# A two-layer attention kernel on 8 cores: side-by-side last key tile, more queries through DRAM, keys folded into Wq, new order

## The chip, the cores and the metric

The kernel runs on one Trainium2 chip, as the same program on 8 cores. Each core takes one batch element of x (256 x 160) and its 1601 context tokens of width 96; weights are the same for all. No core talks to another. The metric is the device time of one execution in microseconds, that of the slowest core.

## What is computed

Two attention layers, one after the other, on `x` (S = 256 rows, D = 160):

```
# layer 0: 20 heads of 8, two sets of 16 tokens, gated by a sigmoid each
q = x @ w_q.T
z = gate_a * attend(q, k_anat, v_anat) + gate_d * attend(q, k_dis, v_dis)
h = z @ w_out.T + b_out + x
# layer 1: 8 heads of 20
enc, ca = ctx[:1597], ctx[1597:]                # 1597 keys and 4 more tokens
hs = mha(h @ Wq, enc @ Wk, enc @ Wv)            # the large part: 8 x 256 x 1597 scores
ca_q1 = (ca.T @ Wq_ca)[indices]                 # 96 rows, repeated to 256
ca_hs1 = mha(ca_q1, h, h)
ca_hs2 = mha(ca_hs1 @ Wq, ca @ Wk_ca, ca @ Wv_ca)
out = (hs + ca_hs2) @ Wout + b_out + h
```

## The kernel before, in words

All engines follow one list of steps, `ORDER` (read by `plan()`, L103): each engine runs, in that order, the steps of its own dictionary `do`, and waits on semaphores for the others. An engine never overtakes a step of its own that waits. SyncE (SP) has no part in the list: its block is a fixed sequence of DMA issues with waits between them.

**Scores to float32 accuracy in bfloat16.** Queries and keys of layer 1 are split into three bfloat16 parts (`qp`, `kp`); six products of parts are stacked along the contraction, so a head of 20 becomes 122 rows (`KR`: 2 rows for the maximum and 6 x 20). `ka` and `qa` hold these stacks. The key stack `ka` is filled by DMA from `kp`: SP's `move` (L348) issues 12 transfers for heads 0 and 1, then 6 for heads 2 to 5. Heads 6 and 7 go through the DRAM scratch `kscr3`. The query stack `qa` is filled in two ways. Heads 0 to 3 by TensorE: step `place` multiplies the parts with a selection matrix `sel` (`place:0` and `place:1` for heads 0 and 1, a query half each, `place:2` for heads 2 and 3), and ScalarE copies the result into `qa`. Heads 4 to 7 by SP: once both halves are split (`q3_ready`), it stores `qp` into the DRAM scratch `qscr` (L375), waits for that, and loads six stacks back (L380, `qa_loaded`).

**The large attention** works in four pairs of heads. `max:n` (32 steps, 8 for each pair: two key halves, two query halves, two heads) computes scores with queries in the partitions into the banks `sx`, and VectorE takes their maxima (L1017). The first step of pair 1 is `max:8`, of pair 2 `max:16`. `max_rows:p` puts a pair's maxima into rows 0 and 1 of `qa`. `scores:p:t` computes transposed scores of key tile t (13 tiles of 128 keys, the last with 61), into two `ring` banks; ScalarE takes the exponential (`pr`, L782). `values:p:i` multiplies two tiles with `v`, into `U`. `collect`, `turn_z`, `join`, `last` and `project` end the pairs. Matmuls with 32 output rows are issued in fours (`mm4`) on four column groups of the array, which run side by side.

**The context branch** has the steps `caq`, `ca_scores`, `ca_turn`, `ca_first` (result `c1T`), `ca_second` (c1T times Wq, result `c2T`), `ca_scores2` (times the keys `k2b`), `ca_repeat`. The `ring` steps (`USES`) also compute keys, values, and `vw`, the context values times Wout.

The waits ahead of a `max` step are written in `max_scores` (L565). Before the change pair 1 asks for the placed queries of heads 2 and 3 and for its keys, and pair 2 for the loaded stacks:

```
elif n == SLOTS:
    pe.wait_ge(qa_ready, 3)
    pe.wait_ge(ka_loaded[1], 16 * TERMS)
elif n == 2 * SLOTS:
    pe.wait_ge(qa_loaded, 16 * TERMS)
    pe.wait_ge(qa_zeroed, 1)
```

## Time and profile before

| | us |
|---|---|
| median of 3 runs (lowest, highest) | 83.56 (83.32, 85.49) |
| the profiled execution | 83.54 |
| its span, slowest core (core 5) | 81.8 |
| spans of all cores | 80.7 to 81.8 |
| busy PE, DVE, ACT, POOL | 76.1, 54.1, 54.4, 19.1 |

The span is the time from the first to the last instruction of a core; the execution's time lies 1.74 us above it. PE is TensorE's matrix work, PEld its weight loads, DVE VectorE, ACT ScalarE, POOL GpSimd, SP SyncE. "SPq" is SyncE issuing a DMA; the time beside it is that of issuing, not of the transfer. A matmul's recorded duration includes its way through the array, so the distance between the starts of two groups says what a group costs, and its duration does not. A float32 matmul has two records, a bfloat16 one has one.

### The profile page before, as it was taken

The numbers are of one execution on the slowest core, as the hardware profiler recorded it, in microseconds if no ns is written. First come the engines' busy times: TensorE is split into PE (matmuls) and PEld (weight loads), VectorE is DVE, ScalarE is ACT, GpSimd is POOL, SyncE is SP. The second block draws the span as 40 slices with busy tenths as digits, with TensorE's granted clock in tenths as the row PEclk, the third lists the DMA queues.
The fourth block names the chain that finished last, engine by engine and source line by source line (L and its number), as shares of the span: only waits on it lengthen the run. The fifth ranks groups of instructions, "written<-read, shape, count | busy, mean of one in ns | idle before, by whom it ended". The sixth has DMA issues, their size and how long they took to land.

```text
span 81.8 us, 3388 instructions; the slowest of 8 cores (80.7 to 81.8 us)
## 1 busy us (share of the span) xinstructions
PE 76.1 (93%) x1445; PEld 54.9 (67%) x1445; DVE 54.1 (66%) x111; ACT 54.4 (67%) x118; POOL 19.1 (23%) x36
## 2 busy tenths in 40 slices
PE   6989997999999899999999998999999999999930
PEld 2359674699766565756686775877667776879810
DVE  0015899997539999979786778489998950102080
ACT  0701297696822447539998797499999989999400
POOL 7244899309350001273800000000000000000000
PEclk9999999999999999999999999999999999999999
DMA  0799985953236668602453640000000000000002
GB/s 6 99 216 210 181 292 74 330 159 99 64 94 175 152 157 187 151 26 79 93 144 91 172 115 6 8 0 8 0 0 8 0 8 0 8 0 8 0 16 68
DMA packets 5556, 7.17 MB, mean 88 GB/s; under 512 B 978, under 2 KB 4422, under 8 KB 5542
## 3 DMA queue, kind: packets, MB, share of 16 engines
q1 hardware_dynamic: 5062, 6.68, 32.1%
...
q8 instruction: 11, 0.18, 0.9%
q14 instruction: 3, 0.02, 0.1%
HBM read 3.86 MB, written 0.74 MB: 56 GB/s over the span
## 4 chain that ended last, share of the span: by engine, by line
PE 76%; DVE 13%; DMA 5%; issue 2%; ACTq 0%; DVEq 0%
PE sx L400 21%; PE U L400 18%; PE ring L400 18%; PE M L400 14%; DMA wk<-w 5%; DVE e L932 3%; PE U L410 3%; DVE mx L1017 2%; DVE o L1084 2%; PE sx L410 1%; DVE kr L932 1%; DVE m0x L952 1%; DVE d L962 1%; DVE hT L986 1%; DVE qp L932 1%
## 5 line engine op out<-in xcount | busy, mean ns | idle before, releaser
L1017 DVE TENSOR_REDUCE mx<-sx 128x1 f32<-128x800 f32 (+1 forms) x32 | 30.3, 982 | 4.1 <-PE sx L400 4.0
L782 ACT ACTIVATE pr<-ring 128x512 f32<-128x512 f32 (+1 forms) x46 | 26.2, 598 | 3.5 <-PE ring L400 2.5
L400 PE MATMUL ring<-qa,ka 122*32 122x256 bf16 (+1 forms) x352 | 19.6, 273 | 0.2
L400 PE MATMUL sx<-ka,qa 122*32 122x400 bf16 (+1 forms) x256 | 17.1, 334 | 0.0
L400 PE MATMUL U<-pr,v 128*32 128x256 f32 (+1 forms) x208 | 16.7, 355 | 0.4 <-issue 0.4
L400 PEld LDWEIGHTS ring<-qa,ka 122*32 122x32 bf16 (+1 forms) x352 | 10.7, 95 | 5.2 <-ACT pr L782 1.6
L400 PEld LDWEIGHTS sx<-ka,qa 122*32 122x32 bf16 x256 | 7.3, 96 | 2.6 <-issue 0.8
L400 PEld LDWEIGHTS U<-pr,v 128*32 128x32 f32 x208 | 7.7, 110 | 1.4 <-issue 0.8
L1127 POOL TENSOR_TENSOR kp<-kr,kp 128x400 bf16<-128x400 f32 x4 | 4.5, 1152 | 3.3 <-ACT kp L782 3.3
L782 ACT ACTIVATE pc<-M,cm 128x256 f32<-128x256 f32 x6 | 2.8, 470 | 3.6 <-DVE cm L1035 3.6
L400 PE MATMUL M<-const-bfloat16-1.0 128*128 128x512 bf16 (+1 forms) x11 | 4.1, 420 | 0.0
L400 PE MATMUL ring<-cT,wk 96*128 96x400 f32 (+1 forms) x16 | 4.1, 505 | 0.0
L400 PE MATMUL U<-const-bfloat16-1.0 128*128 128x512 bf16 x6 | 3.2, 538 | 0.8 <-PEq L1255 0.8
L1127 POOL TENSOR_TENSOR pc<-pc,crec 128x512 f32<-128x512 f32 x3 | 3.1, 1040 | 3.2 <-DVE crec L1040 3.2
L1089 DVE TENSOR_REDUCE sev<-cT 96x1 f32<-96x16 f32 x1 | 0.2, 166 | 5.2 <-DMA wk<-w 5.2
L782 ACT ACTIVATE pr<-sx 128x512 f32<-128x512 f32 x6 | 3.5, 608 | 0.0
L1062 DVE RECIPROCAL rec<-M 128x4 f32<-128x4 f32 x3 | 0.5, 177 | 4.5 <-PE M L400 4.5
L782 ACT ACTIVATE qa<-M 2x512 bf16<-2x512 f32 (+1 forms) x5 | 2.7, 543 | 1.0 <-PE M L400 0.9
L400 PE MATMUL M<-hT,caqb 128*32 128x256 f32 x48 | 3.2, 382 | 0.0
L782 ACT ACTIVATE e<-e 128x320 f32<-128x320 f32 (+1 forms) x3 | 1.7, 557 | 2.2 <-DVE e L932 2.1
L400 PE MATMUL sx<-pr,v 128*32 128x128 f32 x52 | 3.1, 274 | 0.0
L782 ACT ACT_TABLE_LOAD x1 | 1.3, 1283 | 2.6 <-issue 2.6
...
## 6 DMA issues: line engine op xcount, KB each, us to landing
...
```

The lines of the kernel that those rows point to most:

```text
L400: return nc.tensor.matmul(o, lhs, rhs, start=start, stop=stop)
L410: return nc.tensor.transpose(o, i, ident)
L782: return nc.scalar.activation(o, i, func, **kw)
L932: return nc.vector.tensor_tensor(o, a, b, op)
L952: nc.vector.reduce_max(m0x[:, t, g], groups(bank), AX.X).then_inc(m0_ready, 1)
L962: nc.vector.reduce_sum(d0[:, t, g], groups(e0[:, t, w]), AX.X).then_inc(d0_summed, 1)
L986: last = nc.vector.scalar_tensor_tensor(out=hT[:, g, qt[t]], in0=h_bank[t][:, g * P:(g + 1) * P], scalar=E("b0p")[:, g:g + 1], in1=hT[:, g ...
L1017: nc.vector.tensor_reduce(mx[:, p, half, 2 * t + h % 2:2 * t + h % 2 + 1], both, AX.XY, ALU.max)\
L1062: nc.vector.reciprocal(rec[:, p], o[:, :, :, D1]).then_inc(rec_ready, 1)
L1084: nc.vector.scalar_tensor_tensor(out=o1[:, t, :], in0=project_bank(t, j)[:, HP * (1 - j):HP * (1 - j) + D], scalar=rec[:, FIRST, t, j:j + ...
L1089: nc.vector.reduce_sum(sev[:, :], cT[:, 0:T0], AX.X).then_inc(sev_ready, 1)
L1127: return nc.gpsimd.tensor_tensor(o, a, b, op)
```

## The change

- **Last key tile.** Its 61 keys (padded to 64 columns with zeros) are taken once for each query half, into rows 0 to 63 and 64 to 127 of one bank; the exponential is 128 x 256 where it was 61 x 512, and `v` has one tile more, so that each half of the rows meets its own query half.
- **Queries of heads 2 and 3** go through `qscr` like those of heads 4 to 7. `place:2` is gone. SP stores both groups of `qp` (two transfers) and loads six heads back in each of six transfers. `max:8` waits for `qa_loaded`.
- **Context keys folded into Wq.** The ring step `vw` also computes `kw`, Wq transposed (a new load `wqt`, 256 KB) times `k2b`; `ca_second` is gone and `ca_scores2` multiplies `c1T` with `kw`. The scale moves into the exponential. The ring steps `caq` and `cak` are issued in pieces of 32 rows.
- **First loads swapped.** ScalarE issues the token weights before the 32 token columns. One of 12 warming matmuls goes.
- **New order** of the steps.

```diff
-NCTX = NKEY + NCA
...
 LAST = NKEY - (KT - 1) * P
 CH, NCH = 400, 4
 KW = CH * NCH
+NCTX = KW + NCA
+HK = 64
...
-WARM = 12
+WARM = 11
...
-kb tokens busy:2 queries0:0 token_values exp0:0 gl scores0:0 gate_exp busy:3 ring:k:0 exp0:1 gz max0:0
...
+kb tokens gz rest:0 busy:2 queries0:0 busy:3 ring:k:0 max0:0 max0:1 sub0:0 sub0:1 gl exp0:0 scores0:0 exp0:1
...
+split:1 ring:caq:0 ring:k:4 max:2 max:3 rest:4 place:1 turn_h ca_scores:0 max:4 ca_weigh:0 second_part:4 max:5
+ring:v:3 ring:v:4 ca_scores:1 max:6 max:7 ca_weigh:1 ca_turn:0 ca_scores:2 ring:cak:0 max:8 max:9 ca_weigh:2
+ring:vw:0 max_rows:0 max:10 max:11 scores:0:0 scores:0:1 ca_turn:1 max:12 max:13 scores:0:2 scores:0:3 ca_turn:2
...
+        wqt = sb("wqt", [P, G, G, P])
...
-        vw = sb("vw", [P, D])
+        vwk = sb("vwk", [P, D + G * H1 * NCA])
+        vw, kw = vwk[:, 0:D], vwk[:, D:].rearrange("p (a n) -> p a n", a=G)
...
-        qscr = nc.dram_tensor("qscr", (3, HG, PAD, S), bf16).ap()
+        qscr = nc.dram_tensor("qscr", (3, H1, PAD, S), bf16).ap()
...
-        PLACES = ((U, 256, (0, 1), qt[0]), (M, 256, (0, 1), qt[1]), (U, 0, (2, 3), slice(0, S)))
+        PLACES = ((U, 256, (0, 1), qt[0]), (M, 256, (0, 1), qt[1]))
...
-            sp.wait_ge(ones_set, 1)
+            sp.wait_ge(ones_set, 2)
...
+            sp.dma_start(wqt[:, :, :, :], wqtw).then_inc(wqt_loaded, 16)
...
-            sp.dma_start(qscr.rearrange("a h r n -> (h r) a n"), qp[:, :, 1, :]).then_inc(qscr_done, 16)
-            sp.wait_ge(qscr_done, 16)
+            for g in range(G):
+                sp.dma_start(qscr[:, g * HG:(g + 1) * HG].rearrange("a h r n -> (h r) a n"), qp[:, :, g, :]).then_inc(qscr_done, 16)
+            sp.wait_ge(qscr_done, 16 * G)
             on_its_own(sp)
             for t in range(TERMS):
                 rows = slice(MR + t * D1, MR + (t + 1) * D1)
-                sp.dma_start(qa[rows, HG:H1, :], qscr[PARTS_Q[t]].rearrange("h r n -> r h n")[0:D1])\
+                sp.dma_start(qa[rows, HP:H1, :], qscr[PARTS_Q[t], HP:].rearrange("h r n -> r h n")[0:D1])\
                   .then_inc(qa_loaded, 16)
...
-                for t in range(3 * i, min(3 * i + 3, KT)):
-                    rows = P if t < KT - 1 else LAST
-                    last = mm(bank[0:rows, t % 3 * D:(t % 3 + 1) * D], cT[:, t * P:t * P + rows], wk1[:, OW1["wv1"]])
+                for t in range(3 * i, min(3 * i + 3, KT - 1)):
+                    last = mm(bank[:, t % 3 * D:(t % 3 + 1) * D], cT[:, t * P:(t + 1) * P], wk1[:, OW1["wv1"]])
+                if i == KT // 3:
+
+                    for q in range(QT):
+                        last = mm(bank[q * HK:(q + 1) * HK, 0:D], cT[:, (KT - 1) * P:KW], wk1[:, OW1["wv1"]])
...
-                        last = mm(bank[:, g * NC2:(g + 1) * NC2], wqca[:, g * P:(g + 1) * P], can[:, :])
+                        last = mm4(bank[:, g * NC2:(g + 1) * NC2], wqca[:, g * P:(g + 1) * P], can[:, :])
...
-                            last = mm(bank[:, (G * i + g) * NCA:(G * i + g + 1) * NCA],
+                            last = mm4(bank[:, (G * i + g) * NCA:(G * i + g + 1) * NCA],
...
+                    pe.wait_ge(wqt_loaded, 16)
+                    for a in range(G):
+                        for g in range(G):
+                            at = D + (a * G + g) * HG * NCA
+                            last = mm4(bank[:, at:at + HG * NCA], wqt[:, g, a, :], k2b[:, g].rearrange("p h t -> p (h t)"))
...
                 elif n == SLOTS // 2:
                     pe.wait_ge(qa_ready, 2)
                 elif n == SLOTS:
-                    pe.wait_ge(qa_ready, 3)
                     pe.wait_ge(ka_loaded[1], 16 * TERMS)
-                elif n == 2 * SLOTS:
                     pe.wait_ge(qa_loaded, 16 * TERMS)
                     pe.wait_ge(qa_zeroed, 1)
...
-                rows = P if t < KT - 1 else LAST
                 for i in range(HP):
-                    last = mm4(score_bank(n)[0:rows, i * S:(i + 1) * S], ka[:, HP * p + i, t * P:t * P + rows],
-                              qa[:, HP * p + i, :])
+                    if t < KT - 1:
+                        last = mm4(score_bank(n)[:, i * S:(i + 1) * S], ka[:, HP * p + i, t * P:(t + 1) * P], qa[:, HP * p + i, :])
+                    else:
+
+                        for q in range(QT):
+                            last = mm4(score_bank(n)[q * HK:(q + 1) * HK, i * P:(i + 1) * P], ka[:, HP * p + i, t * P:KW],
+                                       qa[:, HP * p + i, qt[q]])
                 last.then_inc(st_full, 1)
...
-                            at = (HP * j + t % 2) * PAD
-                            last = mm(bank[at:at + PAD, :], v[:, t, HP * p + j, :],
-                                      pr[:, (p * KT + t) % NP, j * S + cols.start:j * S + cols.stop], t < 2, t >= KT - 2)
+                            for k in range(1 if t < KT - 1 else QT):
+
+                                at = (HP * j + (t % 2 if t < KT - 1 else k)) * PAD
+                                o = bank[at:at + PAD, :] if t < KT - 1 else bank[at:at + PAD, qt[k]]
+                                w = slice(j * S + cols.start, j * S + cols.stop) if t < KT - 1 else slice(j * P, (j + 1) * P)
+                                last = mm(o, v[:, t + k, HP * p + j, :], pr[:, (p * KT + t) % NP, w], t < 2, t == KT - 1)
                 last.then_inc(pv_done, 1)
...
-            def ca_second():
-
+            def ca_scores2():
                 pe.wait_ge(c1_read, 1)
-                pe.wait_ge(*m_free("ca_second"))
-                for g in range(G):
-                    for a in range(G):
-                        last = mm4(M[:, g * NC2:(g + 1) * NC2], wq[:, a, g, :], c1T[:, a, :], a == 0, a == G - 1)
-                last.then_inc(c2_full, 1)
-
-            def ca_scores2():
-                pe.wait_ge(c2_read, 1)
+                pe.wait_ge(vw_read, 1)
                 pe.wait_ge(*m_free("ca_scores2"))
-                for g in range(G):
-                    last = mm(M[0:NC2, g * HG * NCA:(g + 1) * HG * NCA], c2T[:, g, :],
-                              k2b[:, g, :, :].rearrange("p h t -> p (h t)"))
+                for a in range(G):
+                    last = mm4(M[0:NC2, 0:H1 * NCA], c1T[:, a, :], kw[:, a, :], a == 0, a == G - 1)
                 last.then_inc(sc_full, 1)
...
-                rows = P if t < KT - 1 else LAST
-                f(pr[0:rows, n % NP, :], score_bank(n)[0:rows, :], ACT.Exp).then_inc(exp_done, 1)
+                w = HP * S if t < KT - 1 else HP * P
+                f(pr[:, n % NP, 0:w], score_bank(n)[:, 0:w], ACT.Exp).then_inc(exp_done, 1)
...
-            def ca_second():
-                act.wait_ge(c2_full, 1)
-                f(c2T[:, :, :].rearrange("p g c -> p (g c)"), M[:, 0:G * NC2], scale=SC1).then_inc(c2_read, 1)
-
             def ca_exp2():
                 act.wait_ge(sc_read, 1)
-                f(p2[:, :, :], p2[:, :, :], ACT.Exp).then_inc(sc_exp, 1)
+                f(p2[:, :, :], p2[:, :, :], ACT.Exp, scale=SC1).then_inc(sc_exp, 1)
...
+            act.dma_start(wk0[:, :], w0).then_inc(tok_loaded, 16)
             act.dma_start(cT[:, 0:SETS * T0], ctx_t[:, 0:SETS * T0]).then_inc(tok_loaded, 16)
-            act.dma_start(wk0[:, :], w0).then_inc(tok_loaded, 16)
...
-            nc.gpsimd.memset(ones[:, :], 1.0).then_inc(ones_set, 1)
+            nc.gpsimd.memset(ones[:, 0:NKEY], 1.0).then_inc(ones_set, 1)
+            nc.gpsimd.memset(ones[:, NKEY:], 0.0).then_inc(ones_set, 1)
...
-            nc.gpsimd.memset(qa[0:MR, HG:H1, :], 0.0).then_inc(qa_zeroed, 1)
+            nc.gpsimd.memset(qa[0:MR, HP:H1, :], 0.0).then_inc(qa_zeroed, 1)
...
-            nc.gpsimd.memset(v[:, KT - 1, :, 0:D1 + 1], 0.0).then_inc(v_padded, 1)
+            nc.gpsimd.memset(v[:, KT - 1:, :, 0:D1 + 1], 0.0).then_inc(v_padded, 1)
             pool.wait_ge(v_padded, 3)
-            nc.gpsimd.memset(v[0:LAST, KT - 1, :, D1:D1 + 1], 1.0).then_inc(v_padded, 1)
+            for q in range(QT):
+                nc.gpsimd.memset(v[q * HK:q * HK + LAST, KT - 1 + q, :, D1:D1 + 1], 1.0).then_inc(v_padded, 1)
+            pool.wait_ge(v_padded, 5)
...
```

TensorE around the first `max` step of pair 1 (`sx<-ka,qa`), with the semaphores that each piece waits for. Before, from the third `ca_scores` on:

```order
L400 MATMUL M<-hT,caqb 32x256 [waits cs_exp]
L400 MATMUL M<-hT,caqb 32x256 x7
L400 MATMUL sx<-ka,qa 32x400 [waits sx_read,ka_loaded1,qa_ready]
L400 MATMUL sx<-ka,qa 32x400 x7
L400 MATMUL sx<-ka,qa 32x400 [waits sx_read]
L400 MATMUL sx<-ka,qa 32x400 x7
L410 MATMUL U<-em,pc 128x128 [waits hn_ready,pc_ready]
L410 MATMUL U<-em,pc 128x128 x3
L400 MATMUL ring<-lt,v2b 32x160 [waits late_loaded,kv2_ready,v_read]
L400 MATMUL ring<-lt,v2b 32x160 x7
L400 MATMUL sx<-ka,qa 32x399 [waits sx_read]
L400 MATMUL sx<-ka,qa 32x399 x7
```

Now, from `ca_turn:0` on:

```order
L415 MATMUL U<-em,pc 128x128 [waits hn_ready,pc_ready]
L415 MATMUL U<-em,pc 128x128 x3
L405 MATMUL M<-hT,caqb 32x256 [waits cs_exp]
L405 MATMUL M<-hT,caqb 32x256 x7
L405 MATMUL ring<-cT,wca 32x4 [waits ca_loaded,ctx_loaded3,v_read]
L405 MATMUL ring<-cT,wca 32x4 x15
L405 MATMUL sx<-ka,qa 32x400 [waits qa_zeroed,sx_read,qa_loaded,ka_loaded1]
L405 MATMUL sx<-ka,qa 32x400 x7
L405 MATMUL sx<-ka,qa 32x400 [waits sx_read]
L405 MATMUL sx<-ka,qa 32x400 x7
L405 MATMUL ring<-lt,v2b 32x160 [waits late_loaded,kv2_ready,v_read]
L405 MATMUL ring<-lt,v2b 32x160 x7
```

The first piece of `max:8` now names `qa_loaded` among its waits; `ca_turn:0` (`U<-em,pc`) stands ahead of it, and `ring:vw` (`ring<-lt,v2b`) and all that follows stays behind it.

SP's queue, from the last load of weights to the stacks of queries. Before:

```order
L345 DMA lt<-late 128x1004
L354 DMA ka<-kp 20x2x800 [waits k1_ready]
L354 DMA ka<-kp 20x2x800 x2
L354 DMA ka<-kp 20x2x800 [waits k2_ready]
L354 DMA ka<-kp 20x2x800
L354 DMA ka<-kp 20x2x800 [waits ksp_ready]
L354 DMA ka<-kp 20x2x800 [waits k1_ready]
...
L354 DMA ka<-kp 20x4x1600 [waits ksp_ready]
L375 DMA qscr<-qp 128x3x256 [waits q3_ready]
L380 DMA qa<-qscr 20x4x256 [waits qscr_done]
L380 DMA qa<-qscr 20x4x256 x5
```

Now:

```order
L348 DMA lt<-late 128x1004
L349 DMA wqt<-wqtw 128x512
L358 DMA ka<-kp 20x2x800 [waits k1_ready]
L358 DMA ka<-kp 20x2x800 x2
...
L358 DMA ka<-kp 20x4x1600 [waits ksp_ready]
L380 DMA qscr<-qp 128x3x256 [waits q3_ready]
L380 DMA qscr<-qp 128x3x256
L385 DMA qa<-qscr 20x6x256 [waits qscr_done]
L385 DMA qa<-qscr 20x6x256 x5
```

The load of `wqt` stands ahead of the 18 moves `ka<-kp`, the store `qscr<-qp` is doubled, and the six loads carry 20x6x256 where they carried 20x4x256. The place of the stores behind the 18 moves is the same.

## Rows read from the trace of the kernel before

**Rows 1.** The page: busy us of each engine, share of the span, instructions.

```profile
PE 76.1 (93%) x1445; PEld 54.9 (67%) x1445; DVE 54.1 (66%) x111; ACT 54.4 (67%) x118; POOL 19.1 (23%) x36
```

**Rows 2.** Windows of the span: busy us and instructions per engine, clock, DMA, GB/s.

```profile
35.67:45.00 9.33, 9.24 (x233) 6.58 (x233) 7.51 (x10) 7.80 (x18) 3.59 (x5) 1.00 0.36 90
45.00:55.00 10.00, 9.61 (x221) 7.28 (x223) 7.51 (x15) 7.93 (x17) 0.00 (x0) 1.00 0.22 61
...
65.00:78.00 13.00, 12.97 (x384) 10.55 (x378) 2.92 (x11) 10.99 (x23) 0.00 (x0) 1.00 0.02 4
```

**Rows 3.** Timeline of SP's queue, whole span: start, us of issuing, line, transfer.

```profile
...
12.12 0.42 SPq L345 DMA_DIRECT2D lt<-late  x1
12.66 16.35 SPq L354 DMA_DIRECT2D ka<-kp  x18
29.13 0.97 SPq L375 DMA_DIRECT2D qscr<-qp  x1
36.09 2.69 SPq L380 DMA_DIRECT2D qa<-qscr  x6
39.30 2.09 SPq L386 DMA_DIRECT2D kscr<-kpr  x4
...
```

**Rows 4.** Waits of SP's queue: what it waited for, us, times, longest.

```profile
SPq L260 <- DMA qscr<-qp: 5.9, 1, 5.9
SPq L260 <- DMA kscr<-kpr: 1.5, 1, 1.5
```

**Rows 5.** DMA issues: size, median us from issue to landing.

```profile
qscr<-qp SPq DMA_DIRECT2D x1, 192.0 KB, 6.9
out<-o SPq DMA_DIRECT2D x2, 80.0 KB, 1.6
```

**Rows 6.** The page: DMA traffic in 40 slices of 2.05 us.

```profile
GB/s 6 99 216 210 181 292 74 330 159 99 64 94 175 152 157 187 151 26 79 93 144 91 172 115 6 8 0 8 0 0 8 0 8 0 8 0 8 0 16 68
```

**Rows 7.** Timeline, all engines, around the place of `max:8`.

```profile
27.70 0.83 PE L400 MATMUL U<-qp,sel 128*32 128x256 bf16 x24
...
35.67 0.86 PE L400 MATMUL sx<-ka,qa 122*32 122x400 bf16 x16
...
36.47 0.66 PE L410 MATMUL U<-em,pc 128*128 128x128 f32 x4
```

**Rows 8.** Timeline, all engines, second cross attention.

```profile
43.57 0.84 PE L400 MATMUL M<-c1T,wq 128*32 128x96 f32 x32
44.23 0.52 PE L400 MATMUL sx<-ka,qa 122*32 122x399 bf16 x8
...
45.48 0.51 PE L400 MATMUL M<-k2b,c2T 128*96 128x16 f32 x4
```

**Rows 9.** The chain that ended last, in order of time: start, us, what.

```profile
60.74 0.22 PE ring L400 x8
60.96 0.43 PE U L400 x8
...
66.01 0.15 PE M L400 x16
```

**Rows 10.** ScalarE's groups by form: busy us, mean ns.

```profile
L782 ACT ACTIVATE pr<-ring 61x512 f32<-61x512 f32 x4 | 2.4, 588 | 0.1
L782 ACT ACTIVATE us<-U 128x256 f32<-128x256 f32 x3 | 1.1, 382 | 0.0
```

**Rows 11.** Timeline of the start, and the last slow and first fast filling matmuls.

```profile
0.74 0.39 ACTq L909 DMA_DIRECT2D cT<-ctx_t  x1
...
0.78 0.58 PE L400 MATMUL U<-const-bfloat16-1.0 128*128 128x512 bf16 x1 [0.78 <-PEq L1255]
...
3.72 0.41 PE L400 MATMUL M<-const-bfloat16-1.0 128*128 128x512 bf16 x1
...
3.96 0.38 PE L400 MATMUL U<-const-bfloat16-1.0 128*128 128x512 bf16 x1
...
4.18 0.38 PE L400 MATMUL M<-const-bfloat16-1.0 128*128 128x512 bf16 x1
```

More of the change, by code:

```diff
@@ L80 @@
 ORDER = """
-kb tokens busy:2 queries0:0 token_values exp0:0 gl scores0:0 gate_exp busy:3 ring:k:0 exp0:1 gz max0:0
-queries0:1 sub0:0 second_part:0 max0:1 sub0:1 sum0:0 rest:0 ring:k:1 sum0:1 ring:k:2 second_part:1 scores0:1
-invert0:0 invert0:1 weigh0:0 turn0:0:0 rest:1 weigh0:1 turn0:0:1 ring:k:3 values0:0 exp0:2 gate vb max0:2
-early_v:0 second_part:2 second_part:3 sub0:2 rest:2 rest:3 project0:0 sum0:2 early_v:1 early_v:2 residual0:0
-invert0:2 queries:0 turn0:1:0 weigh0:2 turn0:1:1 ring:caq:0 values0:1 split:0 place:0 project0:1 residual0:1
@@ L86 @@
-max:0 max:1 queries:1 split:1 ring:k:4 max:2 max:3 place:1 place:2 rest:4 ca_scores:0 max:4 max:5 ring:v:3
-second_part:4 max:6 ca_scores:1 max:7 ca_weigh:0 ring:v:4 ring:cak:0 turn_h ca_weigh:1 ca_scores:2 max:8 max:9
-ca_weigh:2 ca_turn:0 ring:vw:0 max:10 max_rows:0 ca_turn:1 max:11 scores:0:0 scores:0:1 ca_turn:2 scores:0:2
-max:12 max:13 scores:0:3 values:0:0 scores:0:4 ca_first scores:0:5 max:14 scores:0:6 ca_second max:15 scores:0:7
-scores:0:8 ca_scores2 scores:0:9 values:0:1 scores:0:10 max:16 max_rows:1 max:17 scores:0:11 ca_exp2 scores:0:12
@@ L96 @@
[L96 to L99 removed]
+kb tokens gz rest:0 busy:2 queries0:0 busy:3 ring:k:0 max0:0 max0:1 sub0:0 sub0:1 gl exp0:0 scores0:0 exp0:1
+gate_exp sum0:0 sum0:1 invert0:0 invert0:1 queries0:1 ring:k:1 ring:k:2 weigh0:0 token_values second_part:0
@@ new lines @@
+weigh0:1 scores0:1 rest:1 turn0:0:0 turn0:0:1 gate vb max0:2 second_part:1 sub0:2 rest:2 rest:3 sum0:2 ring:k:3
+residual0:0 invert0:2 values0:0 exp0:2 second_part:2 early_v:0 project0:0 early_v:1 second_part:3 early_v:2
+weigh0:2 queries:0 split:0 turn0:1:0 turn0:1:1 values0:1 residual0:1 place:0 project0:1 max:0 max:1 queries:1
+split:1 ring:caq:0 ring:k:4 max:2 max:3 rest:4 place:1 turn_h ca_scores:0 max:4 ca_weigh:0 second_part:4 max:5
+ring:v:3 ring:v:4 ca_scores:1 max:6 max:7 ca_weigh:1 ca_turn:0 ca_scores:2 ring:cak:0 max:8 max:9 ca_weigh:2
@@ new lines @@
+ring:vw:0 max_rows:0 max:10 max:11 scores:0:0 scores:0:1 ca_turn:1 max:12 max:13 scores:0:2 scores:0:3 ca_turn:2
+max:14 scores:0:4 scores:0:5 max:15 ca_first scores:0:6 scores:0:7 values:0:0 ca_scores2 max:16 scores:0:8
+scores:0:9 values:0:1 max_rows:1 max:17 scores:0:10 scores:0:11 max:18 ca_exp2 values:0:2 scores:0:12 values:0:3
+ca_weigh2 scores:1:0 max:19 scores:1:1 max:20 scores:1:2 values:0:4 scores:1:3 ca_repeat scores:1:4 max:21
+scores:1:5 values:0:5 values:0:6 max:22 scores:1:6 max:23 scores:1:7 values:1:0 collect:0 scores:1:8 max:24
@@ new lines @@
+scores:1:9 values:1:1 scores:1:10 values:1:2 scores:1:11 max:25 max_rows:2 max:26 scores:1:12 values:1:3
+scores:2:0 max:27 scores:2:1 scores:2:2 max:28 scores:2:3 max:29 scores:2:4 values:1:4 scores:2:5 max:30
+scores:2:6 values:1:5 values:1:6 scores:2:7 max:31 scores:2:8 values:2:0 scores:2:9 collect:1 scores:2:10
+values:2:1 scores:2:11 max_rows:3 values:2:2 scores:2:12 values:2:3 scores:3:0 scores:3:1 scores:3:2 values:2:4
+values:2:5 values:2:6 scores:3:3 scores:3:4 scores:3:5 scores:3:6 collect:2 values:3:0 values:3:1 scores:3:7
@@ L100 @@
+turn_z values:3:2 scores:3:8 scores:3:9 scores:3:10 scores:3:11 join scores:3:12 values:3:3 values:3:4 last:0
+last:1 project:0 project:1
 """
@@ L106, in plan, with program @@
     return [(s[0], tuple(int(a) if a.isdigit() else a for a in s[1:])) for s in steps]
-def program(nc, x_t, x_e, ctx_t, ca_n, early, late, w0, wv0w, w1, wcaw, wq0w, wo0w, wo0bw, wqw, wqcaw, out):
+def program(nc, x_t, x_e, ctx_t, ca_n, early, late, w0, wv0w, w1, wcaw, wq0w, wo0w, wo0bw, wqw, wqtw, wqcaw, out):
     fp32, bf16 = mybir.dt.float32, mybir.dt.bfloat16
@@ L182, in program @@
         pcT = sb("pcT", [P, QT, CT * P])
-        c1T, c2T = sb("c1T", [P, G, NC2]), sb("c2T", [P, G, NC2])
+        c1T = sb("c1T", [P, G, NC2])
         p2w = sb("p2w", [NC2, P])
@@ L1238 @@
     wo0 = cols(t(L0_xattn_w_out))
+    wq = cols(rows(L1_xattn_Wq)).reshape(P, G, G, P)
     repeat = np.linspace(0, NC2 - 1, S).astype(np.int64)
```

65 lines of the change are left out of this document (33 added, 32 removed).

## The prediction

> **What bounds the kernel now.** I read the page first: TensorE has work in 93% of the span, no other engine has more than 67% [rows 1]. The windows say the same for the long middle and the end: 9.24 of 9.33 us, 9.61 of 10, 12.97 of 13 [rows 2]. VectorE is the next in the middle (7.51 of 9.33 and of 10.00 us) and nearly free at the end. So work taken from TensorE shortens the kernel, if nothing that TensorE waits for comes later than now. Since it runs its list in order, one late operand stops all that stands behind it. So the second reading is of what comes by DMA and when it is asked for: the timeline of SP's queue [rows 3] and its waits [rows 4]. SP issues without a pause from the last load of weights, through the 18 moves of keys (12.66 to 29.0), to the store of the queries at 29.13. There it waits 5.9 us for the store to land, and issues the six loads of `qa` from 36.09 to 38.8. Nothing in the trace shows a wait of TensorE for them, as they are asked for only at pair 2. The third reading is the place where the change asks for them: `max:8` starts at 35.67 [rows 7], **before SP has issued even the first of these loads**.
>
> **The gate at `max:8`.** Everything ahead of it on TensorE can at best be early; everything behind it starts from the moment in which the six loads have landed. So the sum has two parts, the moment of landing and what is left from there on.
>
> The landing, term by term:
> - The first load of `qa` is issued at 36.09 now [rows 3].
> - The load of `wqt` stands ahead of the moves. SP is limited by issuing there, so it moves all behind it. The load of `late`, also over 128 rows, takes 0.42 us and the next issue starts 0.54 after it [rows 3]: +0.5.
> - The second store of queries. Its issue is 0.97 us [rows 3]. Its data are 192 KB more; at the 150 to 190 GB/s that the slices around 24 to 35 us show [rows 6] they take 1.0 to 1.3 us. From below: nothing, if the first store's 6.9 us [rows 5] were all waiting behind the moves, and the second one's data ran beside it. From above: 2.0, issue and data one after the other. I take +1.2, since both stores are on the queue that is still draining the moves, so data add up but issuing is hidden.
> - The six loads take 2.69 us to issue [rows 3] with 80 pieces of 512 bytes each, and now have 120. From below 2.69, from above 1.5 times that, 4.0. The store with 384 pieces takes 0.97 and the weights with 128 rows 0.42 [rows 3], so more pieces cost little: I take 3.0.
> - From the last issue's end to landing: the scratch of keys takes 1.5 us [rows 4], an output transfer 1.6 us from its issue's start [rows 5], about 1.1 from its end. I take 1.5.
>
> 36.09 + 0.5 + 1.2 + 3.0 + 1.5 = **42.3 us**, with ends at 40.3 (36.09 + 0.4 + 0 + 2.69 + 1.1) and 44.1 (36.09 + 0.5 + 2.0 + 4.0 + 1.5).
>
> In words of the Trainium skill, "DMA: Bandwidth & Descriptors", section "Anatomy of one DMA", a transfer has a fixed part of about 2.0 us, most of it the receipt of the last write, and it is heaviest where the target is the HBM. By that figure for the last term the sum would be 42.8, an estimate from that page; the 1.5 us of the trace stands in mine.
>
> What is left behind the gate. Now it is 81.8 - 35.67 = 46.1 us. From this go:
> - **Last key tile, scores.** Eight matmuls of 256 columns cost 0.22 us in the chain [rows 9]; eight of 128 columns half: 0.11, in each of 4 pairs: -0.44.
> - **Last key tile, values.** Four matmuls of 256 columns in float32 (8 records), side by side, cost 0.43 [rows 9]. The last tile has only two, on half of the column groups, and takes the same 0.43. Now four of 128 columns fill all groups: 0.21. Three pairs save 0.21 each, and the last pair (two halves of 128 columns, now twice 64) as much in all: -0.84.
> - **Its exponential**: 588 ns, and a 128x256 copy of ScalarE 382 ns [rows 10]. Three of four are hidden under TensorE, the last stands in the end's chain: -0.2.
> - **`ca_second`**: its group starts at 43.57 and the next at 44.23 [rows 8]: -0.66. ScalarE's copy of `c2T` was hidden beside scores. `ca_scores2` (45.48, 0.51 [rows 8]) drops from 96-wide weights to 32-wide ones: about -0.2, at least 0. The new `kw`, 32 short records, is priced by 16 records of 42 columns in 0.15 us [rows 9]: +0.3; `vwk` on ScalarE is 64 columns longer, hidden.
> - **`ca_turn:0`** stood behind `max:8` (36.47, 0.66 [rows 7]) and now stands ahead of it: -0.66.
>
> 46.1 - 0.44 - 0.84 - 0.2 - 0.66 - 0.2 + 0.3 - 0.66 = **43.4 us**.
>
> **Hidden, all of it ahead of the gate:** `place:2` (24 matmuls of 256 columns at 27.70 [rows 7], at 0.22 us for eight 0.66), the swapped first loads (the first issue of ScalarE takes 0.39 us [rows 11], which the token weights no longer wait for), one filling matmul, the smaller `caq` and `cak`, and the delays too: GpSimd's longer fills, `caq` later in the order, the turned `h`. TensorE comes to `max:8` at about 35.67 - 0.4 - 0.66 + 0.66 = 35.3, with 7.0 us to wait. If that cover were gone, the two would give 1.1 us. Behind the gate VectorE has its 24 maxima left as now, and room for them. The key stack for pair 3 is issued by SP behind the loads, some 4 us later than the 42.97 at which the keys' scratch has landed now (39.30 + 2.09 and 1.5 more [rows 3, 4]), while pair 3 is asked for some 15 us behind the gate: no wait.
>
> **The pace after the wait.** The start shows what an idle TensorE costs: the eight filling matmuls of 512 columns that start at 0.78 to 3.72 stand 0.42 us apart, the pace of 1.2 GHz; 3.96 and 4.18 are 0.22 apart, that of 2.4 [rows 11]. (The windows print a clock of 1.00 from the first microsecond on, so it is the distance that speaks.) Half pace for 2.94 us loses 1.5 us. Whether 7 us in the middle do the same, no row shows: the bounds are 0 and 1.5, and I take 1.5, since the only idle stretch in the trace is followed by it. The Trainium skill, "TensorE: Matmul & The Clock Gate", section "Loop structure matters more than you think", says that matmuls which wait long for a DMA start again at the low clock; by it 1.5 is right, without it the sum is 1.5 lower.
>
> **Sum.** 42.3 + 43.4 + 1.5 = 87.2 us of span. The profiled execution is 1.74 us longer than its span (83.54 against 81.8): **88.9 us**. It stands at 83.54 to the median of 83.56, so nothing is to be shifted. That is 6% slower.
>
> **The rivals.**
> - *Same gate, no slow pace*: 87.4.
> - *Short gate*: all terms of the landing at their lower end, full pace: 40.3 + 43.4 + 1.74 = 85.4. For it: the 6.9 us of the store are mostly waiting. Against it: two stores and larger loads at no cost.
> - *Long gate*: 44.1, and slow pace: 90.7. The same comes out (90.2) if the half tiles don't run side by side and the 1.28 us are not saved.
> - *The other side, faster*: the store's wait is due to the backlog of moves, and that is gone. SP then has its two issues from 29.6, lands them by 31.7 to 33.1, and the six loads by 35.5 to 37.6; the gate costs TensorE little or nothing: 35.5 + 43.4 + 1.74 = 80.7, up to 82.7. Below a landing of 36.7 us this makes the kernel over 2% faster. Against it: the moves are the same, issued from the same queue in the same order, only 0.5 us later, and DMA moves 150 to 190 GB/s until the store lands [rows 6].
>
> **How the numbers follow.** Gate with slow pace 0.52, without 0.20, short gate 0.08, long gate 0.15, other side 0.05. The forecast is the likeliest, 88.9. The range 86.0 to 90.7 leaves out the other side, the short gate and a rest beyond the long one, some 0.18. A measurement here tells 2% from no change, that is 81.9 and 85.2: slower 0.90; within 0.06 (half of the other side and part of the short gate); faster 0.04.
>
> **What would show it.** In the profile after, TensorE stands idle for about 7 us ahead of the first `sx<-ka,qa` of pair 1, ended by a DMA of `qa` (40 to 44 us), VectorE and ScalarE idle beside it; SP's queue shows two stores from about 29.6 and six loads from about 37.8. Behind it groups of 8 scores matmuls stand 0.43 us apart for some 3 us, then 0.22. No `c1T,wq` group; last-tile scores of 0.11, and an exponential below 0.4. The prediction is wrong if loads of `qa` are issued before 35 us, if TensorE reaches `max:8` later than they land, or if the rest behind the gate is not near 43 to 45 us.

## The result, and the profile after

The changed kernel takes **89.36 us** (median of 4 runs, 89.25 to 89.61); the kernel before, on the same chip, 83.44 us. The ratio is 1.073, with a 95% interval of 1.069 to 1.078: **7% slower**, where 88.9 us was predicted. (Some executions were disturbed and ran some per cent longer; the medians below count them, the ratios leave them out.)

The page of the changed kernel: the span of the slowest core, busy us of each engine, some of the rows of 40 slices of the span (2.18 us each), and the shares of the chain of work that ended last.

```profile
span 87.3 us, 3503 instructions; the slowest of 8 cores (85.5 to 87.3 us)
PE 76.0 (87%) x1502; PEld 54.1 (62%) x1502; DVE 53.8 (62%) x111; ACT 52.1 (60%) x117; POOL 19.7 (23%) x38
PE   6999999998998997600999999999999999999930
DVE  0004799996299998900548797997999971010280
PEclk9999999999999999998555999999999999999999
PE 59%; SPq 18%; DMA 10%; DVE 4%; issue 3%; ACT 2%; DVEq 0%
```

TensorE is busy for as long as before (76.0 us, 76.1 in [rows 1]), yet its share has fallen from 93% to 87%: the time was added as idleness. The slices show where: in the 18th and 19th TensorE has nothing, VectorE has nothing either, and the clock of the 20th to 22nd is half. The chain names the cause: 18% is SP's queue and 10% DMA.

SP's queue in the changed kernel (start, us of issuing, line, transfer), to be held against [rows 3]:

```profile
11.90 0.42 SPq L349 DMA_DIRECT2D wqt<-wqtw  x1
13.17 16.38 SPq L358 DMA_DIRECT2D ka<-kp  x18
29.67 2.48 SPq L380 DMA_DIRECT2D qscr<-qp  x2
37.18 2.72 SPq L385 DMA_DIRECT2D qa<-qscr  x6
```

The two stores are issued from 29.67, SP waits for them, and the six loads start at 37.18. TensorE's timeline on the same core, with the reduction of VectorE behind it (the bracket is the idle time ahead of a group and what ended it):

```profile
35.92 0.45 PE L405 MATMUL ring<-cT,wca 96*32 96x4 f32 x32
41.61 1.52 PE L405 MATMUL sx<-ka,qa 122*32 122x400 bf16 x16 [5.23 <-DMA qa<-qscr]
42.52 1.89 DVE L1031 TENSOR_REDUCE mx<-sx 128x1 f32<-128x800 f32 x2 [5.21 <-PE sx L405]
...
47.90 0.86 PE L405 MATMUL sx<-ka,qa 122*32 122x400 bf16 x16
```

`max:8` starts at 41.61, released by a load of `qa`, after 5.23 us in which TensorE had nothing; before it started at 35.67 without a wait [rows 7]. The same 16 matmuls take 1.52 us behind the wait, and 0.86 both in [rows 7] and six microseconds later. The windows (busy us and instructions per engine, clock, DMA share, GB/s) show for how long:

```profile
36.40:41.60 5.20, 0.00 (x0) 0.02 (x1) 0.90 (x5) 1.02 (x4) 1.04 (x1) 0.92 0.35 88
41.60:46.80 5.20, 5.19 (x100) 3.71 (x100) 3.04 (x5) 0.94 (x2) 2.00 (x3) 0.50 0.50 126
46.80:50.00 3.20, 3.20 (x53) 2.03 (x52) 2.33 (x3) 2.65 (x5) 0.00 (x0) 0.88 0.51 136
```

The granted clock is 0.50, 1.2 of 2.4 GHz, for all of the 5.2 us behind the wait, and is back at about 47.6. All eight cores have the gate: `max:8` starts at 40.5 to 41.6, after 4.1 to 5.4 us of waiting.

The end holds what the side-by-side tile saves:

```profile
80.45 0.29 PE L405 MATMUL ring<-qa,ka 122*32 122x128 bf16 x8
80.85 0.42 ACT L797 ACTIVATE pr<-ring 128x256 f32<-128x256 f32 x1
...
82.35 1.30 PE L405 MATMUL sx<-lt,us 128*32 128x162 f32 x32
```

The last exponential is 0.42 us where it was 0.588 [rows 10]. From `max:8` to `project` (`sx<-lt,us`, 76.99 before) there are 82.35 - 41.61 = 40.7 us; over the eight cores 39.7 to 40.7. Before, five cores have 40.1, core 2 40.4, core 4 40.7 and the profiled core 5 41.3. That five to six microseconds at half clock add so little says that the rest behind the gate has become cheaper.

### The profile page after: what moved, and what is told of

Read it like the earlier page. It is cut to its first block, busy times and chain, and to the rows that moved or that the text cites. A ratio compares the mean times of both kernels' runs of the same rounds, so it can differ in the third digit from the quotient of the medians.

```text
span 87.3 us, 3503 instructions; the slowest of 8 cores (85.5 to 87.3 us)
## 1 busy us (share of the span) xinstructions
PE 76.0 (87%) x1502; PEld 54.1 (62%) x1502; DVE 53.8 (62%) x111; ACT 52.1 (60%) x117; POOL 19.7 (23%) x38
## 4 chain that ended last, share of the span: by engine, by line
PE 59%; SPq 18%; DMA 10%; DVE 4%; issue 3%; ACT 2%; DVEq 0%
PE sx L405 19%; PE ring L405 15%; PE U L405 15%; SPq L358 14%; PE M L405 8%; DMA qscr<-qp 7%; DMA qa<-qscr 2%; SPq L385 2%; PE U L415 2%; DVE o L1098 1%; SPq L380 1%; DVE mx L1031 1%; ACT pT L797 1%; ACT pr L797 1%; ACT kp L797 0%
## 5 line engine op out<-in xcount | busy, mean ns | idle before, releaser
L797 ACT ACTIVATE pr<-ring 128x512 f32<-128x512 f32 (+1 forms) x46 | 25.0, 580 | 3.5 <-PE ring L405 3.0
L405 PE MATMUL sx<-ka,qa 122*32 122x400 bf16 (+1 forms) x256 | 17.4, 359 | 5.2 <-DMA qa<-qscr 5.2
L405 PE MATMUL ring<-qa,ka 122*32 122x256 bf16 (+1 forms) x368 | 17.5, 275 | 0.1
L405 PE MATMUL U<-pr,v 128*32 128x256 f32 (+2 forms) x224 | 14.0, 340 | 0.0
L405 PEld LDWEIGHTS ring<-qa,ka 122*32 122x32 bf16 x368 | 9.9, 98 | 5.5 <-ACT pr L797 2.4
L405 PEld LDWEIGHTS U<-pr,v 128*32 128x32 f32 x224 | 6.4, 110 | 1.0 <-ACT pr L797 0.2
L1141 POOL TENSOR_TENSOR kp<-kr,kp 128x400 bf16<-128x400 f32 x4 | 4.0, 989 | 2.7 <-ACT kp L797 2.6
L405 PE MATMUL U<-const-bfloat16-1.0 128*128 128x512 bf16 x6 | 3.8, 626 | 0.8 <-PEq L1275 0.8
L1141 POOL TENSOR_TENSOR caqb<-caq,em 128x384 f32<-128x384 f32 x2 | 1.9, 989 | 5.6 <-ACT caq L797 5.6
L797 ACT ACTIVATE q<-sx 80x256 f32<-80x256 f32 x2 | 0.7, 370 | 3.8 <-PE sx L405 3.8
```

What stands on the lines that cost most here:

```text
L405: return nc.tensor.matmul(o, lhs, rhs, start=start, stop=stop)
L797: return nc.scalar.activation(o, i, func, **kw)
L1141: return nc.gpsimd.tensor_tensor(o, a, b, op)
```

## The experiments

The theory behind them: the queries of heads 2 and 3, asked for by `max:8` and coming through DRAM, cost the time; they come late because the DMA engines have a backlog of key moves when the store is issued; the idle time then costs once more, by the clock. The rivals: another part of the change is slow; the loss is something that the idle time hides; the store is late because of SP's own queue. Each kernel starts from the changed kernel ("changed") or from the one before. Ratios are to the kernel before.

### The gate taken out, and the gate alone

**e1_gate_undone** is the changed kernel with the queries of heads 2 and 3 placed by TensorE as before.

```diff
-... rest:4 place:1 turn_h ...
+... rest:4 place:1 place:2 turn_h ...
-PLACES = ((U, 256, (0, 1), qt[0]), (M, 256, (0, 1), qt[1]))
+PLACES = ((U, 256, (0, 1), qt[0]), (M, 256, (0, 1), qt[1]), (U, 0, (2, 3), slice(0, S)))
-  (max:8)  pe.wait_ge(qa_loaded, 16 * TERMS)
+  (max:8)  pe.wait_ge(qa_ready, 3)      (qa_loaded at max:16; one store, loads of four heads)
```

> The changed kernel with the queries of heads 2 and 3 placed by TensorE again (place:2 behind place:1, one store of 192 KB, six loads of four heads, qa_loaded asked for at pair 2); all else of the change stays. Theory (the gate costs all of the loss): TensorE reaches max:8 at about 36.3 + 0.66 = 37.0 us without a wait, some 43.1 to 43.4 us follow at full pace, 1.9 outside the span: 82.0 to 82.3 us, 1 to 2% faster than the kernel before, and no half clock. Rival (the new order or the other parts cost time themselves): 85 us or more with no wait at max:8.

Measured: 84.14 us, ratio 1.012 (1.006 to 1.018). The gate and its clock are worth 89.36 - 84.14 = 5.2 us: most of the loss. But the rest of the change gives no gain, where 1.3 to 1.6 us were expected. Five rows tell why: of e1's core 6 two of TensorE's waits (what for, us, times, longest), the start of `max:8` and SP's two output transfers, and beside them those of the kernel before (core 5):

```profile
PE U L414 <- ACT qa L800: 0.8, 1, 0.8
PE U L414 <- POOL pc L1144: 0.5, 1, 0.5
37.64 0.86 PE L404 MATMUL sx<-ka,qa 122*32 122x400 bf16 x16
78.27 1.73 SPq L398 DMA_DIRECT2D out<-o  x2
...
78.73 1.34 SPq L394 DMA_DIRECT2D out<-o  x2
```

TensorE reaches `max:8` at 36.6 to 37.6 on the cores, where it was 35.3 to 36.2: in the middle of the cores 1.0 us later. The new order makes it wait for ScalarE's copy and for GpSimd's `pc`, and does `ca_turn:0` (0.66 us) ahead of `max:8`. From there to `project` it needs 38.9 us on all eight cores, where most had 40.1: of the 1.2 us saved behind the gate, 1.0 are lost ahead of it.

The rest of the loss stands at the very end. From `project` to the end of the span e1 takes 5.4 to 5.8 us, where the kernel before takes 4.7 to 4.8 and the changed kernel 4.8 to 5.0. SP issues the second output transfer 0.5 us behind VectorE's last result instead of 0.1, and it lands up to 0.3 us later after its issue. The profiles of e2, e6 and e9 have this **long tail** too (5.2 to 5.8 us), those of the other runs don't (4.7 to 5.2). No part of the change is common to the four; the cause was not found. With another 0.4 us outside the span (below) the tail makes up e1's 0.9 us. The changed kernel lacks the tail, so its gate is worth nearer 5.8 than 5.2 us, about all of the loss.

**e2_gate_alone** is the kernel before with the gate and nothing else: the queries of heads 2 and 3 through `qscr`, asked for at `max:8`.

```diff
-... place:1 place:2 rest:4 ...
+... place:1 rest:4 ...
-  sp.dma_start(qscr...(qp[:, :, 1, :]))
+  for g in range(G): sp.dma_start(qscr[..g..], qp[:, :, g, :])    (six heads in each load)
-  (max:8)  pe.wait_ge(qa_ready, 3)
+  (max:8)  pe.wait_ge(qa_loaded, 16 * TERMS)
```

> The kernel before with only the queries of heads 2 and 3 sent through DRAM (two stores, six loads of six heads, asked for at max:8, place:2 gone), its own order otherwise. Theory: the loads land at 41.0 to 41.6 us, TensorE waits some 6 us from 35.0 on, then 46.1 us of work as before and 2.3 for the half clock: 91.3 us (90.5 to 92). Rival (the wait only shows because the other parts made the kernel shorter ahead of it): 88 or less.

Measured: 91.77 us, 1.104 (1.096 to 1.111), as expected. SP's loads and the group behind them:

```profile
37.14 2.71 SPq L381 DMA_DIRECT2D qa<-qscr  x6
...
41.82 1.53 PE L401 MATMUL sx<-ka,qa 122*32 122x400 bf16 x16 [6.22 <-issue]
```

The gate is there, with the same half-pace 1.53, though the bracket says "issue" and no DMA: the label of a wait can fail where the time is right. The loads come as late as in the changed kernel (36.2 to 38.1 on the cores) with no `wqt` ahead of the moves. So the kernel with the gate alone is 91.8 - 83.3 = 8.5 us slower, of which 0.7 are the long tail: the gate costs some 7.8 us in the old order and 5.8 in the new one, whose later arrival it hides in part. From `max:8` to `project` it takes 41.9 to 42.9 us against 40.1: the half clock alone costs about 2 us here.

### The clock, apart from the wait

**e3_kept_busy** puts 23 more filling matmuls of 512 columns ahead of `max:8`, so that TensorE works while it waits. They write a free bank and compute nothing that is used.

```diff
-... ring:cak:0 max:8 ...
+... ring:cak:0 keep:23 max:8 ...
```

> The changed kernel with 23 matmuls of 512 columns on constants, whose results nobody reads, put ahead of max:8, into a bank that is free there: 23 x 0.22 = 5.0 us, so that TensorE is busy in most of the wait. Theory (the half clock behind the gate costs some 2.3 us on top of the wait): no granted clock of 0.50, max:8 starts at 41.6 as now, and the time is 87.0 us (86.6 to 87.6). Rival (behind the gate VectorE's maxima set the pace, the clock costs nothing): 89.0 or more, with the clock at 1.00.

Measured: 88.18 us, 1.059 (1.051 to 1.067). Core 5:

```profile
35.43 5.20 PE L405 MATMUL U<-const-bfloat16-1.0 128*128 128x512 bf16 x23
41.16 0.86 PE L405 MATMUL sx<-ka,qa 122*32 122x400 bf16 x16 [0.52 <-issue]
```

The matmuls of `max:8` take 0.86 again, and the clock is 0.993 to 1.0 on all cores. So idleness had lowered it. The gate stays where it is (40.5 to 42.0 on seven cores), since the queries are no earlier. From `max:8` to `project` all eight cores need 38.5 us, where the changed kernel has 40.5 in the middle: **the half clock costs 2.0 us**. On core 4 of the changed kernel, where the clock is back 2.8 us behind `max:8` and not 5.0 to 6.0, the same stage takes 39.7, 1.2 us more. The median time shows 1.2 of the 2.0: it is that of the slowest core, and in the profiled execution that was core 1, whose first load was issued only at 38.95.

### Why the queries land late

**e4_store_on_act** has the same two stores, issued by ScalarE instead of SP, right behind its copy of `place:1`; SP only waits for them.

```diff
-  sp.dma_start(qscr[..g..], qp[:, :, g, :]).then_inc(qscr_done, 16)
+  (ScalarE, behind the copy of place:1)
+  act.wait_ge(q3_ready, QT)
+  act.dma_start(qscr[..g..], qp[:, :, g, :]).then_inc(qscr_done, 16)
```

> The changed kernel with the two stores of queries issued by ScalarE, behind its copy of place:1 (about 29 us), in place of SP behind its 18 moves; the loads stay on SP, and wait as now. Theory A (the store waits in its own queue behind the moves' data): the stores land at about 33, the loads are issued from then and land at 37.5, the wait at max:8 falls to 1 us or less, full clock: 82.5 to 84.5 us. Rival B (the moves fill the DMA engines, so that a store lands at 36 to 37 from whichever queue): wait and half clock stay, 88 to 89.5 us.

Measured: 88.77 us, 1.068 (1.061 to 1.075). The stores are issued from 27.4 to 28.2, 0.8 to 2.1 us earlier than in the changed kernel. The first load of `qa` starts at 34.96 to 36.90, in the middle of the cores only 0.5 us earlier, and TensorE waits 4.6 to 5.5. So the place behind the 18 moves in SP's queue is not what delays the stores, or only by some tenths. The DMA packets in the trace show what does: on core 5 the stores' 512-byte pieces are under way from 28.5 to 35.8 us, beside the moves' 3200-byte pieces, the last of which end at 35.0. They share the engines with the moves from whichever queue they are asked.

**e11_store_before_last_move** issues the stores one key move earlier: the last `move` follows behind them.

```diff
-  for a in range(3): move(a, 4, ...)
+  for a in range(2): move(a, 4, ...)
   (two stores of qp)
+  move(2, 4, ...)
   sp.wait_ge(qscr_done, 16 * G)
```

> The changed kernel with SP's stores of the queries ahead of the last of the six 250 KB moves of keys, not behind it. Theory (the store lands when the moves' data ahead of it are through, some 1.3 us for 250 KB): the first load of qa is issued 1.0 to 1.5 us earlier, max:8 starts at 39.5 to 40 where it started at 40.5 to 41.6, and the time is 88.1 to 88.5. Rival (all six moves are under way together and share the engines, so the store lands when all are through): no gain, 89.2 or more, since the moved transfer only comes later.

Measured: 88.86 us, 1.066 (1.059 to 1.072): between the two expectations. Core 7, the slowest, shows SP's queue with the move behind the stores:

```profile
28.75 2.67 SPq L380 DMA_DIRECT2D qscr<-qp  x2
31.54 0.78 SPq L358 DMA_DIRECT2D ka<-kp  x1
37.30 2.72 SPq L386 DMA_DIRECT2D qa<-qscr  x6
```

Here the loads are as late as ever; on the other cores they start at 34.5 to 36.4, on five of them 1.2 to 2.0 us earlier than on the same core of the changed kernel. A move behind the store helps these five; the time, that of the slowest core, is 0.5 us less. By what rule the engines divide their time between transfers that are under way was not settled.

### The other parts, one by one

**e5_tile_alone** (before, with only the side-by-side last tile):

```diff
-  mm4(score_bank(n)[0:LAST, ...], ka[.., last tile], qa[:, head, :])
+  for q in range(QT): mm4(score_bank(n)[q * HK:(q + 1) * HK, ...], ka[.., last tile], qa[:, head, qt[q]])
```

> The kernel before with only the last key tile taken for both query halves side by side. Theory (the terms of the sum): 4 x 0.11 of scores, 0.84 of values and 0.2 of the last exponential, 1.5 us less: 81.9 us against 83.4. Rival (the half tiles don't run beside each other, or the last tile of a pair waits for its exponential anyway): 83.0 or more.

Measured: 83.63 us as the median of 10 runs, ratio 0.996 (0.990 to 1.003). Its stage from the query matmul of the second half to `project` is 50.6 to 51.3 us on the cores, against 51.3 to 52.5 before: it saves somewhat under a microsecond inside, where 1.5 were expected. From `max:8` to `project` alone it is 39.4 us on most cores against 40.1: 0.7. But its executions are 2.2 to 2.4 us longer than their spans, where those of the kernel before are 1.7 to 1.95: 0.4 us is given back outside all engines' work.

**e12_padding_alone** has only the padding (`NCTX = KW + NCA`, the longer fills) and none of the tile's new instructions:

```diff
-NCTX = NKEY + NCA
+NCTX = KW + NCA
-nc.gpsimd.memset(ones[:, :], 1.0)
+nc.gpsimd.memset(ones[:, 0:NKEY], 1.0); nc.gpsimd.memset(ones[:, NKEY:], 0.0)
```

> The kernel before with only the context padded by three zero columns in the input (1604 in place of 1601 columns; the four context tokens at the end), nothing else of the side-by-side tile. In e5_tile_alone the time outside the span is 2.25 us, in the kernel before 1.8. Theory A (the wider input costs it): 0.3 to 0.4 us more outside the span, time 83.6. Theory B (it comes with the instructions of the tile): 1.8 outside, 83.3.

Measured: 83.05 us, 0.997 (0.992 to 1.003), with 1.81 us outside the span. Neither a gain nor the loss comes from the padding.

**e6_fold_alone** (before, with only the context keys folded into Wq, and the small pieces of `caq` and `cak`):

```diff
+  sp.dma_start(wqt[:, :, :, :], wqtw)
+  (ring:vw)    last = mm4(bank[:, at:at + HG * NCA], wqt[:, g, a, :], k2b[:, g]...)
-  ca_second
   (ca_scores2) c1T times kw in place of c2T times k2b
```

> The kernel before with only the context keys folded into Wq (load wqt, kw beside vw, ca_second gone) and caq and cak in pieces of 32 rows. Theory: ca_second -0.66, kw +0.3, cak (1.0 us of 128-wide weights, seen as 0.37 from start to start after the change) -0.5, caq 0: some 0.9 us less, 82.5. Rival (the load of wqt moves SP's chain of key moves by 0.5 us, and an 18th input costs outside the span): 83.2 or more.

Measured: 83.81 us, 1.006 (1.003 to 1.010): slightly slower, where a gain of 0.9 us was expected. Core 0 of its profiled execution (84.71 us, the longest of ten):

```profile
37.20 0.86 PE L403 MATMUL sx<-ka,qa 122*32 122x400 bf16 x16 [1.05 <-issue]
```

TensorE waits at `max:8` on all eight cores, 0.3 to 1.25 us, with no query going through DRAM. The bracket names no DMA, but `ka_loaded[1]`, the last of SP's moves, is the only load among what `max:8` waits for there. The DMA packets agree: on the six cores where the end of the moves can be told, their last packet ends 0.57 to 0.59 us before `max:8` starts. So the key stack of pair 1 is **a second gate**. In the kernel before it lay just under the arrival: on cores 1 and 3 that packet ends 0.71 and 0.72 us before `max:8`, 0.14 us to spare. Why the gate is later with the fold is not shown. The moves start no later (12.4 to 13.4, against 12.2 to 13.2 before), though `wqt` stands ahead of them, but SP takes 16.4 to 17.9 us to issue them and not 16.1 to 16.4; e12 below, without `wqt`, has 16.4 to 17.4.

The gate is not all of the miss. From `max:8` to `project` e6 takes 39.98 us, 0.1 less than most cores before, where the prediction's terms for the fold make 0.56. And its profile has the long tail, 0.8 us more than before.

**e9_tile_and_fold** and **e10_tile_fold_wqt_on_act** have both parts in the old order; in the second, ScalarE's queue loads `wqt`, so that SP's moves start as before.

> The kernel before, in its own order, with the last key tile side by side and the fold, and neither the queries through DRAM, the swap nor the new order. Theory (both savings stand behind the place where queries arrive, and add): 1.5 + 0.9 us less, 81.0 us, faster than both kernels. Rival (as e1_gate_undone showed 84.1, the two parts give little and something in them costs): 83 or more; then the loss of e1 is not its order.

Measured: 83.43 us, 0.996 (0.991 to 1.000).

```diff
-  sp.dma_start(wqt[:, :, :, :], wqtw).then_inc(wqt_loaded, 16)
+  act.dma_start(wqt[:, :, :, :], wqtw).then_inc(wqt_loaded, 16)
```

> The kernel before, in its own order, with the last key tile side by side and the fold, and the load of wqt on ScalarE's queue, behind its four loads, in place of SP's ahead of the key moves. Theory (in e6_fold_alone the later key moves make TensorE wait 0.3 to 1.25 us at max:8 on all cores; without wqt ahead of them they land as before): a wait of 0.4 us or less at max:8, and 82.4 to 82.8 us against 83.3, faster than both kernels. Rival (the key stack lands at 36 to 37 by the DMA engines' traffic, wherever wqt is issued): 83.2 or more, with the wait as in e6.

Measured: 83.45 us, 0.999 (0.993 to 1.005). Its profiled execution is a long one (86.06 us) and does not settle the wait: at `max:8` it is 0 to 0.17 us on cores 0, 2 and 4 and 1.7 to 2.7 on the other five. On those three cores there are 50.4 to 50.7 us from the query matmul to `project`, about 1 less than before. SP takes 16.6 to 17.9 us to issue the moves, as long as in e6, so with `wqt` on another queue they are no quicker, and the time is what the rival expected (83.2 or more). In the runs of e9 and e10 that the ratios count, the slowest core's span is mostly 80.8 to 81.3 us, against 80.9 to 82.1 before, and 2.15 to 2.28 us lie outside it: about 0.4 us is won in the span and lost again there.

**e7_swap_alone** (before, with only the first two loads of ScalarE swapped):

```diff
-act.dma_start(cT[:, 0:SETS * T0], ...)
 act.dma_start(wk0[:, :], w0)
+act.dma_start(cT[:, 0:SETS * T0], ...)
```

> The kernel before with only the first two loads of ScalarE's queue swapped. Theory of the prediction (the token weights come 0.4 us earlier and TensorE starts with them): 83.0. Rival, read from the profile after (the data were there at 4.57 us, but TensorE came to them at 5.43, behind its filling matmuls at half pace): no difference, 83.4, with the first token matmul where the last filling matmul ends.

Measured: 83.42 us, 0.999 (0.995 to 1.003). The start of the profile says why it is nothing:

```profile
5.42 0.63 PE L400 MATMUL M<-const-bfloat16-1.0 128*128 128x512 bf16 x1
5.85 0.35 PE L400 MATMUL U<-cT,wk 96*80 96x16 f32 x2
```

On this core all twelve filling matmuls go at half pace, 0.43 apart; the last starts at 5.42, and the first use of the tokens follows it. The data had been there for a while: VectorE reads the tokens at 3.73, and the weights landed 2.1 us after their issue at 0.74. The fillings, whose pace rises at a different moment on each core, set the start on every core here. In the kernel before they do so on seven; on core 5 TensorE waits 0.25 us for the weights, which is the most that the swap can win.

### Useful work in the wait

**e13_pair0_in_the_wait** is the changed kernel in an order that does scores of pair 0 and the context steps ahead of `max:8`, where the changed kernel does them behind it.

```diff
-ring:cak:0 max:8 max:9 ca_weigh:2 ring:vw:0 max_rows:0 max:10 max:11 scores:0:0 ...
+ring:cak:0 ca_weigh:2 ring:vw:0 max_rows:0 scores:0:0 scores:0:1 ca_turn:1 ... values:0:0 max:8 max:9 ...
```

> The changed kernel with work of pair 0 ahead of max:8: vw and kw, max_rows:0, seven score tiles, two ca_turn, ca_first and one value step, some 5 us of TensorE that don't need the loaded queries. Theory: max:8 still starts at 41 to 42, without a half clock and with hardly any idle time; but VectorE's 24 maxima start no earlier, so they end at some 69.5 and pair 3 behind them needs 10 us: 86.5 us (85.5 to 87.2), VectorE now being the bound. Rival (TensorE is the only bound, the covered 4.5 us and the clock's 2 us are both won): 82.8 us or less.

Measured: 88.64 us, 1.065 (1.058 to 1.071): 0.7 us of the 2.9 expected. Core 5:

```profile
39.46 0.62 PE L405 MATMUL ring<-qa,ka 122*32 122x256 bf16 x16 [0.68 <-ACT qa L797]
...
44.35 0.86 PE L405 MATMUL sx<-ka,qa 122*32 122x400 bf16 x16
44.92 2.79 DVE L1031 TENSOR_REDUCE mx<-sx 128x1 f32<-128x800 f32 x3 [6.58 <-PE sx L405]
...
PE sx L405 <- DVE mx L1031: 2.5, 7, 0.5
44.92:70.74 25.82, 22.61 (x592) 14.34 (x588) 24.24 (x37) 17.67 (x35) 0.00 (x0) 1.00 0.12 33
```

TensorE works through the wait (at full clock on seven cores), but `max:8` starts at 44.35, nearly 3 us later, and some 3 us after the loads can be in (36.67 + 2.73 us of issuing + 1.7 = 41.1), and VectorE idles 6.6 us. Behind it TensorE waits seven times for VectorE's maxima (2.5 us). The last maximum ends at 70.7 against 71.4, and `project` comes at 81.7 against 82.35: **the earlier end of the maxima is all that was won.**

The last row is the stretch of the 24 maxima: VectorE is busy for 24.24 of its 25.82 us, TensorE for 22.61. The same stretch of e3, the changed order at full clock, is:

```profile
41.60:68.64 27.04, 26.66 (x752) 19.07 (x747) 24.57 (x38) 23.04 (x47) 2.00 (x3) 1.00 0.15 42
```

There TensorE is the bound (26.66 of 27.04) and VectorE close behind it. From the last maximum to `project` all three kernels (changed, e3, e13) need 11.0 us on every core. So with 4 us of TensorE's work taken out, the stretch from `max:8` to the last maximum gets only 1.1 us shorter (26.4 for 27.5), as VectorE becomes the bound; and this order puts in more than the wait holds, which moves `max:8` itself. An order that fills the wait and no more was not tried.

## Why the prediction was right, and where its steps missed

The mechanism is the one predicted: `max:8` waits for loads that SP issues only when it is already due, and the half clock follows. e1 (without it 84.14) and e2 (it alone 91.77) show it from both sides. By term:

- **The landing**: 42.3 predicted, 41.61 on the profiled core. The first load was put at 36.09 + 0.5 + 1.2 = 37.8; it starts at 37.18, and at 36.26 to 37.23 on the cores against 35.77 to 36.61 before. The second store costs about 0.6 us rather than 1.2: e1, which has `wqt` and one store, starts its loads at 35.9 to 36.6. The +0.5 for `wqt` should have been nothing. The prediction has SP limited by issuing there; but on the profiled core it has issued `wqt` by 12.32 and then waits 0.8 us for ScalarE's keys. On the cores the moves start at 12.3 to 13.2, before at 12.2 to 13.2, and e1's loads are no later than those of the kernel before. The six loads took 2.72 (3.0 predicted), the landing 1.7 from the last issue's end (37.18 + 2.72 = 39.90 to 41.61; 1.5 predicted). The Trainium skill's fixed part of about 2.0 us ("DMA: Bandwidth & Descriptors", "Anatomy of one DMA"), which the section states for transfers on GpSimd's path while these are issued by SP, is above both and 0.3 off; the 1.5 was 0.2 off.
- **The arrival**: 35.3 predicted, 36.4 measured, so the wait was 5.2 instead of 7.0 us (4.1 to 5.4 on the cores). This step missed: the swap of the first loads gives nothing (e7), and the new order adds waits of its own, 0.5 us for `pc` in the changed kernel and 0.8 more with `place:2` back (e1). It didn't touch the time, since the gate covers it; in e1, where the cover is gone, TensorE arrives 1.0 us later than before.
- **What is left behind the gate**: 43.4 us at full pace predicted. e3, at full clock, has 38.5 from `max:8` to `project`, and 4.95 from there to the end (87.3 - 82.35): 43.4. But two errors cancel in it. The savings were put at 2.7 us and are 1.6 (40.1 to 38.5); the base of 46.1 was core 5's, which has 1.2 us more between `max:8` and `project` than five of the others. The terms that were too large are the tile's, put at 1.28 there and worth 0.7 (e5), and the fold's, put at 0.56 and worth 0.1 (e6). What is left, 0.8, fits the 0.66 of `ca_turn:0`.
- **The half clock**: taken as 2.94 us long and costing 1.5, from the start of the kernel. Behind the wait it lasted 6.0 us (41.6 to 47.6) and cost 2.0 in the middle of the cores, 2.3 on the profiled one (40.7 against 38.5 in e3): mis-sized. The Trainium skill's sentence ("TensorE: Matmul & The Clock Gate", "Loop structure matters more than you think"), that matmuls behind a long wait for a DMA start at the low clock, is what the trace shows. Why 6.0 us at half clock lose 2.0 to 2.3 and not 3.0 was not measured apart; at full clock e3 waits 0.24 us for a maximum in that stretch, which is too little to explain it.
- **Outside the span**: 1.74 predicted, 89.4 - 87.3 = 2.1 measured. Not foreseen.
- **Room for VectorE's maxima behind the gate**: right for the changed kernel, where TensorE never waits for one. But the room is small, 24.6 us of work in the 27.0 of e3, and it is why e13's order buys so little of the wait back.

So the sum comes out near partly by luck, as misses cancel: the landing 0.7 earlier, the clock 0.8 and the outside 0.4 dearer on the profiled core, and behind the gate a base and savings that are both too large. The rival "same gate, no slow pace" falls by the clock row and e3, the rival "other side" by the loads' start.
